# Softmax maxima turned by one product and added on 32-row tiles, softmax blocks unsplit, loads staged

## What was changed

- The maxima of all 16 heads are taken by one reduction and written eight columns apart into a zeroed 128 x 128 tile. One product with the identity turns that tile (`mt`), ScalarE evicts it (`mte`), and the maxima are added by products over 32 rows, with `jmask` choosing the head.
- Maxima, exponential, value products and the decay products of the retention are no longer split into halves. The masks are written ahead of the plain and of the turned scores separately.
- The loads are all issued by SyncE and held back by waits on earlier loads; the expert weights come in two parts each.
- The tables are built by wider VectorE operations, and the clearing of buffers on GpSimd is in another order.
- Eight bf16 products of zeros, 128 x 128 by 512, run on TensorE before anything else.

```diff
-    for n in range(2):
-        o += [(("mx", l, n), "DVE", 700, [("sc", l, 0)]),
-              (("sub", l, n), "PE", 470, [("mx", l, n)]),
-              (("ex", l, n), "ACT", 620, [("sub", l, n)]),
-              (("pv", l, n), "PE", 470, [("ex", l, n), ("ve", l, 0)] + [("pv", l, 0)] * n)]
-    o += [(("rc", l, 0), "DVE", 1060, [("pv", l, 1)]),
+    o += [(("mx", l, 0), "DVE", 1380, [("sc", l, 0)]),
+          (("mt", l, 0), "PE", 220, [("mx", l, 0)]),
+          (("mte", l, 0), "ACT", 280, [("mt", l, 0)]),
+          (("sub", l, 0), "PE", 500, [("mte", l, 0)]),
+          (("ex", l, 0), "ACT", 1000, [("sub", l, 0)]),
+          (("pv", l, 0), "PE", 950, [("ex", l, 0), ("ve", l, 0)])]
+    o += [(("rc", l, 0), "DVE", 960, [("pv", l, 0)]),
...
-            (("dm", l, 0), "DVE", 700, [("sc", l, 0), ("decay", "in", 0)]),
-            (("dm", l, 1), "DVE", 700, [("sc", l, 0)]),
-            (("pv", l, 0), "PE", 250, [("dm", l, 0)]),
-            (("pv", l, 1), "PE", 250, [("dm", l, 1), ("pv", l, 0)]),
-            (("y", l, 0), "DVE", 350, [("pv", l, 1), ("gate", l, 0)]),
-            (("res", l, 0), "PE", 220, [("dm", l, 1)]),
+            (("dm", l, 0), "DVE", 1380, [("sc", l, 0), ("decay", "in", 0)]),
+            (("pv", l, 0), "PE", 500, [("dm", l, 0)]),
...
+            s.mx = sb(f"{tag}_mx", [128, H * HD])
+            s.mT = sb(f"{tag}_mT", [128, GT])
...
-            for s in streams:
-                sp.dma_start(s.mask_i[:, :], mask_d[s.number].partition_broadcast(128)).then_inc(s.loaded["mask"], 16)
-            for s in streams:
-                sp.dma_start(s.ctxT[:, :], ctxT_d[s.number]).then_inc(s.loaded["ctx"], 16)
+
+            sp.wait_ge(loaded["a0qk"], 16)
+            sp.dma_start(f.ctxT[:, :], ctxT_d[0]).then_inc(f.loaded["ctx"], 16)
+            sp.dma_start(bo[:, :], rows[0:512].rearrange("(n p) -> p n", p=128), allow_slow_non_contiguous=True).then_inc(loaded["bias"], 16)
+            sp.wait_ge(loaded["a0vo"], 16)
             sp.dma_start(sq[:, 4:8, :], squares[:, 4:8, :]).then_inc(loaded["c0"], 16)
+            sp.dma_start(f.mask_i[:, :], mask_d[0].partition_broadcast(128)).then_inc(f.loaded["mask"], 16)
+            sp.wait_ge(g.loaded["xT"], 16)
+            sp.dma_start(g.ctxT[:, :], ctxT_d[1]).then_inc(g.loaded["ctx"], 16)
+            sp.dma_start(g.mask_i[:, :], mask_d[1].partition_broadcast(128)).then_inc(g.loaded["mask"], 16)
+            sp.dma_start(col[:, :], cols).then_inc(loaded["bias"], 16)
             sp.dma_start(wg_sb[:, :], moe_g).then_inc(loaded["moe_g"], 16)
-            sp.dma_start(w1_sb[:, :, :], moe_w1).then_inc(loaded["moe_1"], 16)
-            sp.dma_start(w2_sb[:, :, :], moe_w2).then_inc(loaded["moe_2"], 16)
-            sp.dma_start(sq[:, 8:12, :], squares[:, 8:12, :]).then_inc(loaded["r1"], 16)
+            sp.wait_ge(loaded["c0"], 16)
+            sp.dma_start(w1_sb[:, 0:4, :], moe_w1[:, 0:4, :]).then_inc(loaded["moe_1"], 16)
+            sp.dma_start(w2_sb[:, 0:8, :], moe_w2[:, 0:8, :]).then_inc(loaded["moe_2"], 16)
+            sp.wait_ge(loaded["moe_1"], 16)
+            sp.dma_start(w1_sb[:, 4:8, :], moe_w1[:, 4:8, :]).then_inc(loaded["moe_1"], 16)
+            sp.wait_ge(loaded["moe_2"], 16)
+            sp.dma_start(w2_sb[:, 8:16, :], moe_w2[:, 8:16, :]).then_inc(loaded["moe_2"], 16)
+            sp.wait_ge(loaded["moe_1"], 32)
             a, b = c1_at["cos"][0], c1_at["sin"][1]
             sp.dma_start(trig[:, :, :].rearrange("p a k -> p (a k)"), consts1[:, a:b]).then_inc(loaded["turn"], 16)
             a, b = c1_at["id32"][0], c1_at["sign"][1]
...
+            sp.dma_start(sq[:, 8:12, :], squares[:, 8:12, :]).then_inc(loaded["r1"], 16)
+            sp.wait_ge(loaded["moe_2"], 32)
             sp.dma_start(sq[:, 12:16, :], squares[:, 12:16, :]).then_inc(loaded["s1"], 16)
             sp.dma_start(sq[:, 16:20, :], squares[:, 16:20, :]).then_inc(loaded["c1"], 16)
-            sp.dma_start(sq[:, 20:21, :], squares[:, 20:21, :]).then_inc(loaded["f1"], 16)
-            sp.dma_start(gw2_sb[:, :, :], gw2r).then_inc(loaded["f1"], 16)
...
+            sp.wait_ge(loaded["r1"], 16)
+            sp.dma_start(sq[:, 20:21, :], squares[:, 20:21, :]).then_inc(loaded["f1"], 16)
+            sp.dma_start(gw2_sb[:, :, :], gw2r).then_inc(loaded["f1"], 16)
             sp.dma_start(base1[:, :], ff_w1).then_inc(loaded["gen1"], 16)
+            sp.wait_ge(loaded["c1"], 16)
             sp.dma_start(tw1_sb[:, :, :, :], ff_tw1).then_inc(loaded["gen1"], 16)
             sp.dma_start(base2[:, :], ff_w2).then_inc(loaded["gen2"], 16)
+            sp.wait_ge(loaded["gen1"], 32)
             sp.dma_start(tw2_sb[:, :, :, :], ff_tw2).then_inc(loaded["gen2"], 16)
...
                     elif name == "sub":
 
-
-                        if due := w.done(s, "mx", l, i):
+                        if due := w.done(s, "mte", l):
+                            pe.wait_ge(s.sem["mte"], due.count)
+                        for j in range(4):
+                            for q in range(GB):
+                                for g in range(4):
+                                    p, t, at = slice(32 * g, 32 * g + 32), slice(SEQ * q, SEQ * q + SEQ), 256 + SEQ * j
+                                    last = mm(ps[t, g, at:at + SEQ], jmask[p, j:j + 1].to_broadcast([32, SEQ]), s.mT[p, t], start=False, stop=True)
+                        last.then_inc(s.sem["sub"], 1)
+                    elif name == "mt":
+                        if due := w.done(s, "mx", l):
                             pe.wait_ge(s.sem["mx"], due.count)
-                        for g in (2 * i, 2 * i + 1):
-                            for j in range(4):
-                                for q in range(GB):
-                                    t, at = slice(SEQ * q, SEQ * q + SEQ), 256 + SEQ * j
-                                    last = mm(ps[t, g, at:at + SEQ], s.mx[t, 4 * g + j:4 * g + j + 1].to_broadcast([SEQ, SEQ]), ident[t, t],
-                                              start=False, stop=True)
-                        last.then_inc(s.sem["sub"], 1)
+                        mm(ps[:, 0, 0:GT], s.mx[:, :], ident[:, :], start=False, stop=True).then_inc(s.sem["mt"], 1)
                     elif name == "pv":
-                        if l == "r1":
-                            if due := w.done(s, "dm", l, i):
-                                pe.wait_ge(s.sem["dm"], due.count)
-                        else:
-                            if due := w.done(s, "ex", l, i):
-                                pe.wait_ge(s.sem["ex"], due.count)
+                        before = "dm" if l == "r1" else "ex"
+                        if due := w.done(s, before, l):
+                            pe.wait_ge(s.sem[before], due.count)
                         if due := w.done(s, "ve", l):
                             pe.wait_ge(s.sem["ve"], due.count)
                         V_ = s.Vc if l in CROSS else s.V
                         for j in range(4):
                             for part in range(1 if l == "r1" else 2):
-                                for g in (2 * i, 2 * i + 1):
+                                for g in range(4):
                                     for q in range(GB):
...
+            pe.wait_ge(emptied, 1)
+            for _ in range(WARM):
+                mm(streams[1].ps[:, 3, :], nothing[:, 0:128], nothing[:, :], start=True, stop=True)
...
                     elif name == "ex":
-                        if due := w.done(s, "sub", l, i):
+                        if due := w.done(s, "sub", l):
                             act.wait_ge(s.sem["sub"], due.count)
-                        o = s.PT[:, 8 * i:8 * i + 8, :].rearrange("p (g j) q -> p g (j q)", j=4)
-                        fn(o, ps[:, 2 * i:2 * i + 2, 256:512], ACT.Exp, scale=SCALE).then_inc(s.sem["ex"], 1)
+                        o = s.PT[:, :, :].rearrange("p (g j) q -> p g (j q)", j=4)
+                        fn(o, ps[:, :, 256:512], ACT.Exp, scale=SCALE).then_inc(s.sem["ex"], 1)
+                    elif name == "mte":
+                        if due := w.done(s, "mt", l):
+                            act.wait_ge(s.sem["mt"], due.count)
+                        fn(s.mT[:, :], ps[:, 0, 0:GT], ACT.Copy).then_inc(s.sem["mte"], 1)
...
                     elif name == "mx":
                         if due := w.done(s, "sc", l):
                             dve.wait_ge(s.sem["sc"], due.count)
-                        i4 = ps[:, 2 * i:2 * i + 2, 0:256].rearrange("p g (j k) -> p g j k", k=SEQ)
-                        v.tensor_reduce(s.mx[:, 8 * i:8 * i + 8].rearrange("p (g j) -> p g j", j=4), i4, AX.X, ALU.max, negate=True)\
+                        if l == "a0":
+                            dve.wait_ge(padded, 1)
+                        i4 = ps[:, :, 0:256].rearrange("p g (j k) -> p g j k", k=SEQ)
+                        v.tensor_reduce(s.mx[:, :].rearrange("p (g j d) -> p g j d", g=4, d=HD)[:, :, :, 0], i4, AX.X, ALU.max, negate=True)\
```

(130 more changed lines are left out.)

22 lines of the change are left out of this document (11 added, 11 removed).

## The computation

```python
x = _layernorm(x + _L0_attn_ref(x, ...))          # a0: causal self attention
x = _layernorm(x + _L0_xattn_ref(x, ctx, mask))   # c0: cross attention with a key mask
x = _layernorm(x + _L0_ffn_ref(x, ...))           # m0: 8 experts, top 2
x = _layernorm(x + _L1_attn_ref(x, ...))          # r1: retention: rotary q and k, decay, gate
x = _layernorm(x + _L1_xattn_ref(x, ctx, ctx))    # s1 then c1: _mha(x, x, x, causal), _mha(h, ctx, ctx)
x = _layernorm(x + _L1_ffn_ref(x, ...))           # f1: weights per sequence, mW1 = W1 + g @ TW1
# every softmax attention:
scores = einsum('bhqe,bhke->bhqk', q, k) / sqrt(8)   # masked where asked
w = softmax(scores, axis=-1)                         # exp(scores - max) / sum
out = einsum('bhqk,bhke->bhqe', w, v) @ Wo + bo
```

## Where the time went without the edit

| what | value |
|---|---|
| time, median of 3 runs | 173.8 us (173.08 to 174.26) |
| profiled execution | 174.41 us, span of its slowest core 172.0 us |
| PE (TensorE) busy | 135.3 us, 79% of the span |
| DVE (VectorE) busy | 67.8 us, 39% |
| ACT (ScalarE) busy | 35.1 us, 20% |
| POOL (GpSimd) busy | 24.6 us, 14% |
| adding of maxima, both streams | 11.2 + 10.3 us of PE busy, 512 records |
| chain that ended last | PE 69%, "issue" 18%, DMA 3% |
| first weights, from issue to landing, in the chain | 5.72 us |

### Profiler output for the unedited kernel

How to read it: one execution, slowest core, us unless ns; L and a number is a source line. 1 busy time by engine, 2 the same in 40 slices (tenths; PEclk the granted TensorE clock), 3 DMA queues, 4 the chain that set the end, 5 groups by cost and what they waited for, 6 DMA issues and landing times.

```text
span 172.0 us, 6554 instructions; the slowest of 8 cores (163.3 to 172.0 us)
## 1 busy us (share of the span) xinstructions
PE 135.3 (79%) x3031; PEld 108.8 (63%) x3031; DVE 67.8 (39%) x189; ACT 35.1 (20%) x92; POOL 24.6 (14%) x63
## 2 busy tenths in 40 slices
PE   0395764659997859999689799779748999999981
PEld 0374753547876759999568578568736884653540
DVE  7725002051535270387748152532133234343312
ACT  3010211001223144555101303204100240110010
POOL 8400000012009012224301300100001000101001
PEclk9999699785699985899956759999985599999999
DMA  3698899930000000000000000000000000000000
GB/s 49 160 319 260 218 267 303 363 133 6 4 4 4 4 0 4 0 2 2 0 8 0 0 4 4 4 6 4 4 8 0 4 4 0 4 0 15 0 0 15
DMA packets 5461, 9.39 MB, mean 55 GB/s; under 512 B 2481, under 2 KB 4154, under 8 KB 4922
## 3 DMA queue, kind: packets, MB, share of 16 engines
q1 hardware_dynamic: 4746, 8.97, 17.5%
q10 hardware_dynamic: 688, 0.01, 0.2%
HBM read 8.85 MB, written 0.13 MB: 52 GB/s over the span
## 4 chain that ended last, share of the span: by engine, by line
PE 69%; issue 18%; DMA 3%; ACT 3%; DVE 3%; POOL 1%; POOLq 0%; SPq 0%
PE f_ps L522 40%; PE s_ps L522 28%; DMA sq<-in_squares 3%; DVE s_mx L984 1%; PE s_ps L716 1%; ACT s_PT L880 1%; DVE s_rz L989 1%; DVE f_rz L989 1%; DVE f_PT L1112 0%; DVE s_x L1026 0%; POOLq L292 0%; PE f_ps L732 0%; POOL f_rstd L1211 0%; PE f_ps L716 0%; ACT tb1T L898 0%
## 5 line engine op out<-in xcount | busy, mean ns | idle before, releaser
L522 PE MATMUL s_ps<-s_PT,onespad 64*32 64x64 f32 x256 | 8.8, 228 | 5.8 <-issue 5.8
L522 PE MATMUL f_ps<-ident,f_mx 64*64 64x64 f32 x256 | 10.3, 244 | 3.1 <-issue 3.1
L989 DVE RECIPROCAL f_rz<-f_ps 128x128 f32<-128x128 f32 x4 | 3.8, 957 | 21.6 <-PE f_ps L522 21.6
L522 PEld LDWEIGHTS f_ps<-ident,f_mx 64*64 64x64 f32 x256 | 9.6, 156 | 3.7 <-issue 3.6
L522 PE MATMUL s_ps<-ident,s_mx 64*64 64x64 f32 x256 | 11.2, 250 | 0.7 <-DVE s_mx L984 0.7
L1211 POOL TENSOR_TENSOR f_rstd<-f_var,neghalf 128x1 f32<-128x1 f32 x6 | 3.3, 549 | 58.1 <-DVE f_var L1021 58.0
L522 PEld LDWEIGHTS s_ps<-ident,s_mx 64*64 64x64 f32 x256 | 10.2, 162 | 1.8 <-DVE s_mx L984 1.2
L522 PE MATMUL f_ps<-f_xT,sq 128*128 128x128 f32 x18 | 4.8, 376 | 8.2 <-DMA sq<-in_squares 7.0
L522 PEld LDWEIGHTS s_ps<-s_PT,onespad 64*32 64x32 f32 x256 | 6.8, 115 | 6.1 <-issue 6.1
L880 ACT ACTIVATE f_PT<-f_ps 128x512 f32<-128x512 f32 x8 | 4.8, 597 | 26.6 <-PE f_ps L522 26.6
L1211 POOL TENSOR_TENSOR s_rstd<-s_var,neghalf 128x1 f32<-128x1 f32 x6 | 3.3, 551 | 47.8 <-DVE s_var L1021 47.8
(11 more groups left out here) (296 smaller groups left out, 292.1 us busy)
## 6 DMA issues: line engine op xcount, KB each, us to landing
tw_sb<-in_ff_tw SPq DMA_DIRECT2D x2, 2048.0 KB, 15.3
w_sb<-in_moe_w SPq DMA_DIRECT2D x2, 1024.0 KB, 10.2
sq<-in_squares SPq DMA_DIRECT2D x4, 256.0 KB, 6.4
base<-in_ff_w SPq DMA_DIRECT2D x2, 256.0 KB, 9.4
sq<-in_squares SPq DMA_DIRECT2D x2, 128.0 KB, 5.8
gw_sb<-in_gw2r SPq DMA_DIRECT2D x1, 128.0 KB, 6.1
f_xT<-in_xT SPq DMA_DIRECT2D x1, 64.0 KB, 2.7
s_xT<-in_xT SPq DMA_DIRECT2D x1, 64.0 KB, 5.7
```

The source lines that it names most:

```text
L522: return nc.tensor.matmul(o, lhsT, rhs, start=start, stop=stop, skip_group_check=True)
L989: v.reciprocal(s.rz[:, :, :], ps[:, 0:2, SEQ:2 * SEQ]).then_inc(s.sem["rc"], 1)
```

## Expected

Bound by TensorE in some stretches, by one stream's chain of waits in others, and in the first 40 us by TensorE's instruction supply; 173.8 - 5 - 4 - 1.5 - 1.5 = 161.8 us, range 155 to 169.

## Measured

Change in run time: -4.2%.

The kernel after takes 166.69 us (median; 166.08 to 171.72) and the kernel before 173.97 us, 0.958 of it with a 95% interval of 0.954 to 0.962: 7.3 us less. The profiled execution took 166.08 us, its slowest core 164.2 us.

What follows compares the result with a forecast made beforehand.

Steps and rivals of the forecast that it cites:

- The step on instruction waits: Waits of 3.06 and 3.96 us while memory queues were full: staging leaves fewer bytes in flight, 4 us of 7 saved.
- The step on the maxima: Adding the softmax maxima on 32-row tiles: some 7 us less TensorE, 5 us gained where both streams want TensorE.
- The first weights: At the start, the first weights took 5.72 us to land beside later loads; 1.5 us was to come back.
- The zeros: Zeros run ahead of the slow early products, such as mask products: the first 5 us should lose 1.5 us.
- The other side: Unsplit steps idle TensorE 1 us in each of ten blocks, expert loads land late; together 177 us; slower 0.04.
- the chain of one softmax alone: From first maximum to last value product: 6.56 us before, about 6.5 us unsplit, so hardly any change.

## Review

### Why the prediction was right in direction and its time 5 us too short

**Outcome.** Forecast 162 us (155 to 169) and faster; measured 166.7 against 174.0, ratio 0.958, and on another chip 0.967. The range held it. Of the 12 us that were added up, 7.3 came, and not from the terms that were to bring them. That they met the range is in part luck: one term was mis-sized, one moved elsewhere, and two hardly reached the end.

**The main cause is the staging of the loads, in company.** With the loads put back as they were and all else of the change kept, the kernel took 171.7 us beside 171.0 of the kernel before on the same chip, and its median core (the median span over all cores and executions) 165.4 beside 165.9, where the change gives 4 to 5 us: nearly nothing of the gain was left (1.0 us by undisturbed executions). The cause within it is TensorE's supply of instructions. Between the first maxima of the first attention and those of the cross attention TensorE waited for instructions for 9.7 us per core before, 6.0 after, and 11.8 with the loads put back; the maxima of the cross attention start at 43.0, 33.4 and 42.8 us. That these are waits for instructions is shown by the trace: all 38 unexplained waits of over 1 us end 1.2 to 1.6 us after a 16 KB packet of instructions has landed. But staging alone, in the kernel before, gave a median core of 166.2 us beside 165.6. It is needed and does not suffice.

**The step on instruction waits failed.** The prediction counted 4 us off two waits of 3.06 and 3.96 us that no instruction explains, as fewer bytes would be in flight. The early ones shrank, but the 4.6 MB of the last weights, which used to have landed by 37 us, now land between 30 and 45 us, under the dense small products of the cross attention. There two new waits of 1.80 and 2.28 us stand, and the sum per core is 12.9 us against 13.6. Holding these loads until the cross attention was over took the sum to 9.8 us, the median core from about 161 to 155.4 us and the time to 162.75 us (undisturbed executions have 0.946 of the kernel before on its chip). The stretch itself fell from 16.3 to 12.8 us per core, at granted clocks from 0.50 to 0.99. So the mechanism was right and its place was overlooked: a load that is deferred lands somewhere else.

**The step on the maxima was sized right as work and wrong as time.** It said 7 us less of TensorE, 5 of them on the path. At unchanged order, adding with 64-row products instead of 32-row ones cost 11.1 us more of TensorE (24.3 against 13.2 us, which includes the turning) and no time: median core 160.5 us against 160.8, though on another chip. Two things went with it. The granted clock between 90 and 130 us, in the mean of the eight cores, was 0.96 with the longer products and 0.80 with the shorter ones, and TensorE was busy 130.9 us in either case in the slowest core. And the waits for instructions were 10.0 us with the longer products and 12.9 with the shorter. How much of the 11.1 us each of the two takes was not separated. Leaving out the turning and eviction as well took 167.7 us against 166.4, undisturbed 167.7 against 164.5, with another order of the engines, so at most some 1 to 3 us of the new adding reach the end.

**The first weights** were to give 1.5 us, as they took 5.72 us to land. That figure was of the slowest core, where the projections started at 7.04 us. The medians of the eight cores are 5.0 us before and 4.8 after, so this step failed too: 0.2 us. The first scores are done 3.2 us earlier (12.1 and 8.9 us), but not for that reason. Without the zeros they are done at 10.1 us, and with the loads put back at 10.2; the wider building of the tables, for which the first mask product waited until 9.87 us, was not tried alone.

**The zeros** were to give 1.5 us. At the start they do nearly that: the first scores are done at 8.9 us with them and at 10.1 without, on the same chip. Only 0.5 us of it reaches the first maxima (9.6 and 10.1 us), as VectorE handles the key mask ahead of them, and that mask is now loaded later and lands after the scores are done. At the end nothing is shown: 167.1 us without zeros against 166.4, median core 159.4 against 160.8, undisturbed 164.5 in both.

**The other side** (the unsplit steps leave TensorE idle by 1 us in each of ten blocks, and weights land late for the experts) did not come at that size. With the halves back, the kernel took 0.972 of the kernel before, and the median core was 159.0 us (undisturbed 160.4): not splitting cost 2 to 3 us at most, by kernels on different chips. That the chain of one softmax alone hardly moves, as the prediction had it, was not tested by itself; with the queues quiet, stream f's stretch from the maxima to the output of the cross attention took 12.3 to 13.4 us, and 10.1 to 11.1 in the kernel before.

**What stays open** is which of the other parts lets the staging pay. The 32-row products (order kept), the zeros and the unsplit steps could each be taken out alone without losing the gain, and with the old adding and no turning about half of it was left; the wider table operations and the new order of masks and clearing were not tried alone.

### What to carry to other kernels

Before a load is deferred, look at what TensorE does when it will land: put it under large products, not under hundreds of small ones. In this kernel of many tiny products three things decided what a microsecond of TensorE saved was worth: idle time of the path, instruction supply, and the clock; sum busy times only after asking which of them ends the stretch. Read a landing time in all cores before it becomes a term: the one that was counted here stood in one core of eight. And test a bundled change both ways, one part alone and all but one part, since here neither told the same as the other.

### What the runs showed of the hardware that was not expected

- TensorE's instructions come by DMA, and the kernel's own loads delay them: one stretch of the same work took 16.3 us per core with loads coming in and 12.8 with the loads held back. The page after has 24 packets of kind "instruction" with 0.39 MB, 16 KB each. The Trainium skill, Runtime: NRT & Kernel Launch, section "Instruction fetch mechanics", says the same size, 16 KiB blocks of 256 instructions, and the trace agrees: the waits lie 256 records apart, and all 38 of over 1 us end 1.2 to 1.6 us after such a packet. It also calls the cost of a block boundary mostly hidden, and there the measurement decides otherwise: 3.61 us in one piece with the queues busy, and 2.26 us at 114 us with them nearly idle (0.02 of their time).
- That last wait has to do with density. In the quiet part of the kernels before and after, from 85 us on, no two of these packets start closer than 3.2 us, and a set of 64 adding products with its 64 weight loads is through in 0.91 us. By that 256 such instructions last 1.8 us (an estimate from these rows), so a long run of them uses up blocks faster than they came.
- The granted clock of TensorE depended on the form and the order of small products, not on either alone. In the mean of 40 us and eight cores it was 0.78 to 0.84 of 2.4 GHz in four profiles with 32-row products in unsplit blocks, 0.96 with 64-row products in the same order, and 0.95 with 32-row products in halves. The trace shows two levels only, so 0.80 means 16 of the 40 us at 1.2 GHz (worked out from it). Why it falls was not tested.
